# The second head group's load of q and k parts issued by SyncE after the last value copy, instead of by ScalarE at the first score unit of chunk 1

**Profile.** How to read it: one execution, slowest core, us unless ns; L and a number is a source line. 1 busy time by engine, 2 the same in 40 slices (tenths; PEclk the granted TensorE clock), 3 DMA queues, 4 the chain that set the end, 5 groups by cost and what they waited for, 6 DMA issues and landing times.

```text
span 784.4 us, 11407 instructions; the slowest of 8 cores (765.4 to 784.4 us)
## 1 busy us (share of the span) xinstructions
PE 747.9 (95%) x4373; PEld 381.7 (49%) x4373; DVE 542.1 (69%) x1051; ACT 419.2 (53%) x799; POOL 105.4 (13%) x122
## 2 busy tenths in 40 slices
PE   2889999999999999999999999999999999999997
PEld 2455633334344434344343444453454444479986
DVE  3687788887788888888887888758268586710022
ACT  0354335565666677767776777656546665233200
POOL 3388210003100000000000000015035000000000
PEclk9987878888899999999999999999999999999999
DMA  6745518000009000054000120010000003548601
GB/s 188 242 150 184 162 29 137 2 0 4 1 14 151 29 1 2 2 95 72 1 2 2 24 86 1 1 28 14 1 15 0 1 0 108 179 143 264 219 14 41
DMA packets 32746, 51.17 MB, mean 65 GB/s; under 512 B 2752, under 2 KB 27835, under 8 KB 31979
## 3 DMA queue, kind: packets, MB, share of 16 engines
q1 hardware_dynamic: 30100, 38.49, 15.5%
q10 hardware_dynamic: 2304, 10.91, 8.2%
q0 software_dynamic: 288, 1.05, 0.4%
HBM read 41.65 MB, written 7.54 MB: 63 GB/s over the span
## 4 chain that ended last, share of the span: by engine, by line
PE 85%; DVE 7%; ACT 3%; DMA 2%; issue 1%; ACTq 1%; POOL 0%; SPq 0%
PE ps L833 16%; PE ps L813 13%; PE ps L725 10%; PE ps L995 7%; PE ps L943 5%; DVE pm L1546 5%; PE ps L1063 4%; PE ps L735 4%; PE ps L1077 4%; PE ps L670 3%; PE ps L751 2%; DMA R<-in_L_attn_Wq_dram 2%; PE ps L878 2%; PE ps L817 2%; ACT R L1202 2%; PE ps L714 2%
## 5 line engine op out<-in xcount | busy, mean ns | idle before, releaser
L1546 DVE TENSOR_REDUCE pm<-ps 128x1 f32<-128x512 f32 (+4 forms) x640 | 342.9, 601 | 69.3 <-PE ps L725 43.8
L1202 ACT ACTIVATE R<-ps 128x512 f32<-128x512 f32 (+1 forms) x560 | 292.1, 595 | 161.1 <-PE ps L813 107.1
L813 PE MATMUL ps<-R 99*128 99x512 bf16 (+3 forms) x640 | 212.5, 358 | 4.1 <-ACT R L1202 3.3
L725 PE MATMUL ps<-R 96*128 96x512 bf16 x384 | 147.6, 398 | 1.7 <-DVE pm L1546 0.8
L833 PE MATMUL ps<-R 128*17 128x512 f32 (+3 forms) x1280 | 137.4, 549 | 0.0
L813 PEld LDWEIGHTS ps<-R 99*128 99x128 bf16 x640 | 61.5, 99 | 58.2 <-ACT R L1202 30.4
L725 PEld LDWEIGHTS ps<-R 96*128 96x128 bf16 x384 | 37.6, 99 | 71.7 <-DVE pm L1546 33.5
L833 PEld LDWEIGHTS ps<-R 128*17 128x17 f32 x1280 | 29.9, 98 | 73.6 <-issue 45.4
L995 PE MATMUL ps<-R 128*128 128x512 f32 x128 | 57.5, 598 | 0.0
L1380 POOL CAST negp<-negm 128x16 bf16<-128x16 f32 x16 | 3.1, 196 | 379.6 <-DVE negm L1565 379.6
L817 PE MATMUL ps<-maskTb,identb 128*128 128x128 bf16 (+2 forms) x176 | 44.1, 250 | 0.0
(11 more groups left out here) (156 smaller groups left out, 828.9 us busy)
## 6 DMA issues: line engine op xcount, KB each, us to landing
R<-in_L_ffn_w_dram SPq DMA_DIRECT2D x16, 1024.0 KB, 7.3
R<-q_parts ACTq DMA_DIRECT2D x3, 768.0 KB
R<-k_parts ACTq DMA_DIRECT2D x3, 768.0 KB
q_parts<-R SPq DMA_DIRECT2D x4, 512.0 KB, 3.8
k_parts<-R SPq DMA_DIRECT2D x4, 512.0 KB, 2.9
R<-in_L_attn_x_dram SPq DMA_DIRECT2D x1, 2048.0 KB, 9.6
R<-q_parts ACTq DMA_DIRECT2D x3, 512.0 KB
R<-k_parts ACTq DMA_DIRECT2D x3, 512.0 KB
```

The source lines that it names most:

```text
L725: last = mm(ps[:, bank, :], qt(4 * c + r), kt(4 * kc, 4), start=True, stop=True)
L813: last = mm(bank[:, i * w:(i + 1) * w], kst[g % 2][0:BROWS, h0 + i, j * P:(j + 1) * P], qst[g % 2][0:BROWS, h0 + i, (c + 1) * CH - w:(c + ...
L1202: A(Eb[s % ESLOTS][:, h0:h0 + n, 0:w], ps[:, u % NST, 0:n * w].rearrange("p (n w) -> p n w", n=n), ACT.Exp, scale=SCALE).then_inc(s_ex, 1)
L1546: mx = lambda o, i: V.tensor_reduce(o, i, AX.X, ALU.max)
```

**Timings so far.**

- time, median of 2 runs: 786.89 us (786.23 to 787.54)
- profiled execution, its time: 786.23 us
- its span on the slowest core (core 1): 784.4 us
- spans of the eight cores: 765.4 to 784.4 us
- granted TensorE clock, core 1: 0.957 of full speed
- PE busy, core 1: 747.9 us (95%)
- DVE busy: 542.1 us (69%)
- ACT busy: 419.2 us (53%)
- chain of waits that ended last: PE 85%, DVE 7%, ACT 3%, DMA 2%

**Computes.**

```python
# x: (4, 2048, 256); 16 heads of 16; mod = silu(c) @ wmod gives sa, ca, ga, sb, cb, gb
h = _layernorm(x) * (1 + ca) + sa
q, k, v = heads(h @ Wq.T), heads(h @ Wk.T), heads(h @ Wv.T)      # (B, 16, 2048, 16)
q, k = _rope(q), _rope(k)
scores = where(causal, einsum('bhqd,bhkd->bhqk', q, k) / sqrt(16), lowest)
out = einsum('bhqk,bhkd->bhqd', softmax(scores), v)
x = x + ga * (merge(out) @ Wo.T)
h = _layernorm(x) * (1 + cb) + sb
x = x + gb * soft_moe(h)                                          # 8 experts of 128 slots
```

**Change tried.** The seven copies of the second group's load leave ScalarE's instruction stream, where they came right behind the first exponential of chunk 1 and behind waits for the parked parts. They go into SyncE's stream, after the parking and first-group transfers and ahead of the loop that issues the `load_bias` copies of chunks 1 to 15, and they wait there for the eighth copy of values (`s_vf` 8). What is loaded, where to, and the semaphore that its reader waits for are the same.

```diff
             qkv_transfers()
 
+            sp.wait_ge(s_vf, 8)
+            load_group(sp, 1, slice(0, T), s_ld[1])
             for k in range(NK):
                 if k:
                     load_bias(sp, k)
...
                 A(Eb[s % ESLOTS][:, h0:h0 + n, 0:w], ps[:, u % NST, 0:n * w].rearrange("p (n w) -> p n w", n=n),
                   ACT.Exp, scale=SCALE).then_inc(s_ex, 1)
-                if u == FIRST_UNIT[FIRST_STEP[1]]:
-
-                    for i in range(QU - RSETS, QU):
-                        act.wait_ge(s_pk[set_of(i)], set_parked(i))
-                    load_group(act, 1, slice(0, T), s_ld[1])
                 for g in range(2, NG):
                     if u == LAST_UNIT_OF_CHUNK[NC * (g - 1) - 1]:
                         load_group(act, g, slice(0, T), s_ld[g % 2])
```

**Forecast.** It took TensorE, busy 95% of the span, to bound the kernel: 8.3 us of new wait less 1.2 us given back, 786.9 + 7.1 = 794.0 us, range 788.0 to 798.5, with 0.95 for within 2%.

**Outcome.** Change in run time: +1.3%.

The changed kernel is slower: the ratio to the kernel before is 1.013, 95% interval 1.007 to 1.019, which is 10.2 us of 785.0 (5.5 to 14.9). The profiled execution took 793.67 us beside 786.23 us before; its slowest core, core 3, has a span of 791.7 us at a granted clock of 0.957, the clock that core 1 had in the profile before. The ratio leaves out the executions in which one die ran at a lower clock than the other, which are 12 of the 14 of the changed kernel.

What follows compares the result with a forecast made beforehand.

Steps and rivals of the forecast that it cites:

- The landing and the wait: First score unit of chunk 1: maxima copies land near 121 us, behind the load's 20.3 us, adding 8.3 us of wait.
- Queue order: SyncE's queue works its copies off in order, so chunk 1's maxima copies land behind the load; score unit some 8 us later.
- The strongest way to the other side: Small maxima copies pass the load's large ones in SyncE's queue; no new wait, 785.6 us; no separate chance given.
- ScalarE's gap: ScalarE's 3.36 us idle before its next exponentials, with TensorE's 0.94 us wait, goes; 1 to 1.5 us back, 1.2 us taken.
- The clock: A clock that drops in the gap of TensorE's wait could add 1 or 2 us; not in the forecast sum.

**Why the prediction was right about the time, and why the queue was not the reason.**

**The main cause.** The change puts a load of 3.19 MB in flight before the four small copies that carry chunk 1's row maxima, and these land only when the load is through: on the slowest core TensorE stands 9.72 us at the first score unit of chunk 1, where the slowest core before did not wait for them (and no core for more than 1.0 us). With the load issued behind those copies instead, the time is that of before (ratio 1.0002, 0.9991 to 1.0012); with half the bytes ahead, at most 0.4 us of the wait is left; with the load 5.6 us later but still ahead, the wait grows from 9.4 to 16.4 us in the mean of the cores.

**The landing and the wait.** The prediction put the copies' landing 23.6 us behind the load's first issue, from the load's bytes at the measured rate, and took a wait of 8.3 us. Measured from that issue to the first score unit are 23.2 to 25.3 us over the cores, and a wait of 8.0 to 11.0 us. This step held.

**Queue order: the reason that the runs do not bear out.** The prediction made the wait depend on the load standing ahead of the copies in SyncE's queue. With the load issued at the same moment on ScalarE's queue, and SyncE's queue free of it, the wait is the same (7.7 to 11.6 us) and so is the time (ratio 1.0115, 1.0095 to 1.0136). What counts is that the load is in flight, on whichever of the two queues. Between 105 and 112 us of that run ScalarE's queue filled 93.8% of the DMA engines' time, and not one packet of SyncE's queue ran on the slowest core, though the copies were issued from 105.4 us. The Trainium skill, page "Trainium Kernel Development and Optimization", section "Key Constraints", says that DMAs issued from different engines run on the same 16 DMA engines and interleave, and that issuing from several only saves the issuer's time. This trace agrees in that the second queue bought the copies no earlier landing. The Trainium skill, page "DMA: Bandwidth & Descriptors", section "Queues, rings and completion order", says that an engine changes between queues packet by packet. By that rule the copies could have come in between the load's packets; the trace shows otherwise: none of their 60 packets ran before 114 us, and 40 ran between 118 and 119 us, behind the load, on that core. Whether the DMA engines held them back, or something on the way to the engines, stays open.

**The strongest way to the other side** was that the small copies pass the large ones, with 785.6 us. They didn't pass, on the same queue or on another.

**ScalarE's gap.** The prediction gave back 1.2 us because ScalarE no longer issues the load. From the first score unit of chunk 1 to the copy that evacuates chunk 0's output the slowest core took 7.44 us before (112.70 to 120.14 us) and 6.32 us with half the load ahead and all of it issued by SyncE (111.67 to 117.99 us), both at a clock of 0.957: 1.1 us locally. With all of the load behind the copies the same stretch took 6.32 us too (110.33 to 116.65 us on its slowest core), and yet that kernel's time was that of before within 0.9 us. The kernel with half the load ahead gained 0.7 us (0 to 1.5). So no run shows that the gap given back reaches the end in full.

**The clock: the term left out of the sum.** The prediction named 1 or 2 us for a clock that drops in the gap, but didn't add it. It dropped: 0.50 from 117 us, with TensorE idle since 111.2 us, and back to 0.81 in the window from 127 us. The same stretch of work took 8.30 us after the wait (120.93 to 129.23 us), 2.0 us more than the 6.32 us at 0.81. The 512-column score matmul shows it too, 0.61 to 0.63 us instead of 0.43 us. Each of the two traces has one earlier spell at 0.50, within 107 to 111 us before and 105 to 109 us after, so that one doesn't enter the difference.

**The sum.** Wait 9.7, clock 2.0, gap given back 1.1: 10.6 us. The two profiles agree with it between the same two instructions, the matmul that clears the output bank ahead of chunk 0 and the copy of chunk 0's output. Before, on core 1:

```profile
97.32 0.44 PE L863 MATMUL ps<-maskb,zerosb 128*128 128x512 bf16 x1
...
120.14 0.59 ACT L1194 COPY R<-ps 128x512 f32<-128x512 f32 x1
```

and after, on core 3:

```profile
95.66 0.44 PE L865 MATMUL ps<-maskb,zerosb 128*128 128x512 bf16 x1
...
129.23 0.58 ACT L1196 COPY R<-ps 128x512 f32<-128x512 f32 x1
```

That is 22.82 us before and 33.57 us after, 10.75 us more, and the measured ratio gives 10.2 us (5.5 to 14.9). The prediction had 7.1 us: the direction and the cause of the wait, a load in flight ahead of the copies, held; the wait was taken 1.4 us too small for the slowest core, and the clock was not in the sum. That the profiled execution at 793.67 us lies so close to the forecast 794.0 us is luck: the forecast started from 786.9 us, where the median of 12 executions is 785.0 us, and the profiled execution's span is only 7.3 us longer than before. It got from its start to chunk 0 1.7 us earlier (95.66 us instead of 97.32 us), and made up another 1.8 us behind chunk 0, which stays unexplained.

**What to carry to other kernels.**

Before a large load is moved earlier, look for the small copies whose landing an engine waits for, and set the load's bytes over the measured rate against the time until they are issued: here 10 us of load fitted ahead of them at no cost, 20 us cost 10 us. Another queue didn't protect such copies here; issuing them first did. ScalarE's idle time of 3.36 us was worth 1.1 us locally and nothing measurable at the end with the load behind the copies; TensorE had waited 0.94 us for it.

**What the runs showed of the hardware that was not expected.**

Copies of 3 KB on a queue with nothing else in it at the time landed only after a 3.19 MB load on another queue. On the slowest core the score unit that needs them started 11.9 us after their last issue ended; in the kernel before, with no load in flight, it started 2.0 us after. And a wait of 10 us of TensorE cost some 2 us more than itself, through a granted clock of 0.50 that stayed for the first 5 us or so of the work behind it.
